# The attention and feed-forward part of a vision tower, with three groups of images in work in a round

## The edit

The attention and feed-forward function is rewritten without hardware loops. The tokens are loaded once and stay in SBUF. The two normalisations become one (centre, squares, one root with `(1 + EPS) / D` and `EPS * EPS`), its squares are taken by ScalarE, gain and bias are applied by ScalarE as it copies the turned tile. A round works on three groups: the scores of one, the context of the group before it, the feed-forward part of the one before that; the last sums of a fourth fall in it too. Attention is turned in 128x128 pieces (two images at once) and values are made for two images by one product. GpSimd takes the multiply of the softmax, the router's product, the ties and the last sums. The attention tile stays a single buffer. Cut to its core, with `feed` for the third group:

```diff
+    tok = sb("tok2", [P, ROUNDS, TL, D])
+    xb, square = sb("xb", [P, 2, TL, D]), sb("square", [P, 2, TL, D])
-    att = sb("att", [P, HEADS, TL, S])
+    att = sb("att", [P, 2, 2 * TL, S])
...
+    def groups(r):
+        return [g if 0 <= g < ROUNDS else None for g in (r, r - 1, r - 2, r - 3)]
...
     @block.sync
+        def load_pos(g):
+            need(sp, added, 2 * g)
+            for hp in range(2):
+                sp.dma_start(pos_in[S * hp:S * hp + S].rearrange("t i a s -> t i (a s)"),
+                             scr_p[2 * TL * g:2 * TL * (g + 1), :, 2 * S * hp:2 * S * (hp + 1)]
+                             .rearrange("i t m -> t i m")).then_inc(pos_ld, 16)
...
     @block.tensor
+        for o in range(ROUNDS):
+            pe.wait_ge(a_x, o + 1)
+            need(pe, a_xtc, o - 1)
+            transposes(xb[:, o % 2], 4 * (o % 2), a_xt)
+            pe.wait_ge(a_xtc, o + 1)
+            need(pe, a_qc, o - 1)
...
-                for n in range(TL):
-                    for hd in range(HEADS):
-                        b = (6, 7, 0, 1, 2, 3, 4, 5)[n]
-                        m = pe.transpose(bk(b)[0:S, P * hd:P * (hd + 1)], att[:, hd, n, :], ident[:])
+            for n in range(4):
+                for hh in range(2):
+                    col = P * (2 * (n % 2) + hh)
+                    m = pe.transpose(bk((2 if half else 6) + n // 2)[:, col:col + P],
+                                     att[:, hh, 8 * half + 2 * n:8 * half + 2 * n + 2, :]
+                                     .rearrange("p i s -> p (i s)"), ident[:])
+            m.then_inc(at_mm, 1)
...
-                for n in range(2 * TL):
-                    b = (6, 7, 0, 1)[n // 4]
-                    m = mm(bk(b)[0:S, P * (n % 4):P * (n % 4 + 1)], x_t[:, S * n:S * (n + 1)], w_t[:, 3, :],
-                           start=True, stop=True)
+            for n in range(TL):
+                col = RT * g + P * n
+                m = mm(bk(2 + n // 4)[:, P * (n % 4):P * (n % 4 + 1)], xn[:, col:col + P], w_t[:, 3, :],
+                       start=True, stop=True)
+            m.then_inc(v_mm, 1)
...
-        rounds(None, 0)
-        with pe.Fori(1, ROUNDS) as o:
-            rounds(o - 1, o)
-        rounds(ROUNDS - 1, None)
+        for r in range(ROUNDS + 2):
+            # in order, where the group exists: queries(scores), keys(scores), turn_att(context, 0 and 1),
+            # scores_of(scores, 0 and 1), turn_x5(feed), context_of(context), hidden(feed, 0 and 1),
+            # turn_w(feed), output(context), values(scores), second(feed)
...
     @block.vector
+        for o in range(1, ROUNDS + 1):
+            if o < ROUNDS:
+                centre(o)
+            scaled(o - 1)
+            if o < ROUNDS:
+                variance(o)
...
+        for r in range(ROUNDS + 2):
+            # x5_of(feed), router(feed), shift(scores), compare(feed), residual(context), sums(scores),
+            # centre_x5(context), rank(feed), square_sums(context), coefficient(feed), variance_x5(context),
+            # bias_y2(feed)
...
+    @block.gpsimd
+        def normal(n):
+            pool.wait_ge(inv_r, n + 1)
+            att_v = att[:].rearrange("p a i s -> p (a i) s")
+            row = inverse[:].rearrange("p (n a) -> p n a", a=1).broadcast_to([P, 4 * TL, S])
+            g.tensor_tensor(att_v, att_v, row, ALU.mult).then_inc(att_n, 1)
+        for r in range(ROUNDS + 3):
+            # last_sums(last), route(feed), tie(feed), normal(scores)
...
     @block.scalar
+        def turned(o):
+            act.wait_ge(a_xt, o + 1)
+            f.activation(xn[0:D, RT * o:RT * (o + 1)], pair(2 * (o % 2))[0:D, :], ACT.Identity, bias=affine[:, 1:2],
+                         scale=affine[:, 0:1]).then_inc(a_xtc, 1)
...
+        for r in range(ROUNDS + 2):
+            # query_copy(scores), key_copy(scores), att_copy(context, 0 and 1), x5_copy(feed),
+            # context_copy(context), gelu(feed, 0 and 1), exponent(scores), value_copy(scores),
+            # square_x5(context), guess_x5(context)
```

More of the change, by code:

```diff
@@ L42 @@
 PIECE = 4 * 3 * 2 * C
-def wait_alone(engine, semaphore, value, passed):
-    engine.wait_ge(semaphore, value)
-    engine.sem_inc(passed, 1)
 def constants():
@@ L985, in sem, with need @@
         return ctx.enter_context(nc.semaphore(name))
+    def need(engine, semaphore, count):
+        if count > 0:
+            engine.wait_ge(semaphore, count)
     bank = [ctx.enter_context(nc.psum_tensor(f"pbank{i}", [P, 2, CH], F32)) for i in range(4)]
@@ L1051, in _ @@
[L1051 to L1056, removed]
+            sp.dma_start(br[:], a["L0_ffn_br"].rearrange("(a b) -> a b", a=1).broadcast_to([P, 1])).then_inc(s3_in, 16)
@@ L1062, in _ @@
             sp.wait_ge(p_out[n], 16 * (S // TL // 2))
[L1063 to L1082, removed]
+        def load_pos(g):
[4 more added lines that the diff above has]
+                             .rearrange("i t m -> t i m")).then_inc(pos_ld, 16)
+        load_pos(0)
+        for r in range(ROUNDS + 3):
+            sums = groups(r)[3]
+            if sums is not None:
+                sp.wait_ge(res, sums + 1)
+                sp.dma_start(out_v[:, sums * TL:(sums + 1) * TL, :], xa[:]).then_inc(out_st, 16)
+            if r + 1 < ROUNDS:
+                load_pos(r + 1)
+        sp.wait_ge(out_st, ROUNDS * 16)
     @block.tensor
@@ new lines, in keys, with turn_att @@
+        def keys(g):
+            need(pe, y2b, g - 2)
+            for n in range(2):
+                m = mm(bk(n), w_t[:, 2, :], xn[:, RT * g + CH * n:RT * g + CH * (n + 1)], start=True, stop=True)
+            m.then_inc(k_mm, 1)
+        def turn_att(g, half, scores):
+            if half == 0:
+                pe.wait_ge(att_n, g + 1)
+                need(pe, h4_r, g)
+            elif scores is not None:
+                pe.wait_ge(q_c, scores + 1)
+            else:
+                pe.wait_ge(v_c, g + 1)
+            for n in range(4):
[5 more added lines that the diff above has]
+            m.then_inc(at_mm, 1)
@@ new lines, in scores_of @@
+        def scores_of(g, half):
+            if half == 0:
+                pe.wait_ge(q_c, g + 1)
+                pe.wait_ge(k_c, g + 1)
+                need(pe, cmp, 4 * (g - 2))
+            for i in range(TL):
+                img = TL * half + i
+                cols = slice(S * img, S * img + S)
+                for hh in range(2):
+                    for hp in range(2):
+                        r = slice(HP * (2 * hp + hh), HP * (2 * hp + hh + 1))
+                        m = mm(bk((0 if half else 4) + hh)[S * hp:S * hp + S, S * i:S * i + S], q[r, cols], k[r, cols],
+                               start=True, stop=True)
+            m.then_inc(sc_mm, 1)
@@ new lines, in turn_x5, with context_of @@
+        def turn_x5(g, context):
+            pe.wait_ge(x5_r, g + 1)
+            if context is not None:
+                pe.wait_ge(at_c, 2 * context + 1)
+            transposes(x5, 6, x5t_mm)
+        def context_of(g, scores):
+            pe.wait_ge(at_c, 2 * g + 2)
+            pe.wait_ge(v_c, g + 1)
+            if scores is not None:
+                pe.wait_ge(added, 2 * scores + 1)
+            else:
+                need(pe, cmp, 4 * (g - 1))
+            for n in range(TL):
+                for hh in range(2):
+                    for hp in range(2):
+                        for i in range(2):
+                            head = 2 * hp + hh
+                            m = mm(bk(4 + i)[HP * head:HP * (head + 1), S * n:S * n + S],
+                                   val[S * i:S * i + S, n, HP * head:HP * (head + 1)],
+                                   att_t[S * i:S * i + S, n, hh, S * hp:S * hp + S], start=True, stop=True)
+            m.then_inc(ctx_mm, 1)
@@ new lines, in hidden, with turn_w @@
+        def hidden(g, half, scores):
+            if half == 0:
+                pe.wait_ge(x5t_c, g + 1)
+            elif scores is not None:
+                pe.wait_ge(added, 2 * scores + 2)
+            else:
+                need(pe, y2b, g)
+            for c in range(2):
+                m = mm(bk((0 if half else 2) + c), w1[:, P * half:P * (half + 1)], x5_t[:, CH * c:CH * (c + 1)],
+                       start=True, stop=True)
+            m.then_inc(hid_mm, 1)
+        def turn_w(g, context):
+            pe.wait_ge(w_ready, g + 1)
+            if context is not None:
+                pe.wait_ge(ctx_c, context + 1)
+            else:
+                need(pe, cmp, 4 * g)
+            for n in range(TL):
+                m = pe.transpose(bk(4 + n // 4)[:, P * (n % 4):P * (n % 4 + 1)], w[:, n:n + 1].broadcast_to([P, P]),
+                                 ident[:])
+            m.then_inc(wt_mm, 1)
@@ new lines, in second @@
+        def second(g):
+            pe.wait_ge(hid_c, 2 * g + 2)
+            for n in range(TL):
+                for c in range(2):
+                    m = mm(bk(0)[:, D * n:D * (n + 1)], hid[:, c, P * n:P * (n + 1)], w2[:, c, :],
```

(223 more changed lines are left out.)

420 lines of the change are left out of this document (135 added, 285 removed).

## The computation

```python
h = h + attn(_layernorm(h))          # attn begins with a second layer norm, with gain and bias
h = h + ffn(_layernorm(h))

# attn: 4 heads of 16, relative positions
scores = (einsum('bhtd,bhsd->bhts', q + u_bias, k) + einsum('bhtd,tshd->bhts', q + v_bias, pos)) / sqrt(16)
ctx = einsum('bhts,bhsd->bhtd', softmax(scores), v)
return ctx @ Wo.T + bo

# ffn: only the best 31 of 64 tokens of an image, ranked by a router weight
weights = x @ wr + br
sel_idx = top_k(weights, 32)[1][:, :31]
y = (gelu(x[sel] @ w1 + b1) @ w2 + b2) * weights[sel]
return scatter(y) + x
```

## Baseline

| | before |
|---|---|
| median of the runs | 5441.36 us |
| the profiled execution's own time / its span | 5448.84 us / 5447.1 us |
| TensorE busy (share of span) | 4383.3 us (80%) |
| VectorE busy | 3009.9 us (55%) |
| ScalarE busy | 3198.1 us (59%) |
| GpSimd busy | 576.2 us (11%) |
| mean granted TensorE clock | 0.831 of full speed |
| first load of the changed part issued | 4831.11 us |
| first normalisation step | 4844.07 us |
| first position product | 4939.71 us |
| first add of position scores in the rounds | 4981.73 us |
| length of a steady round | 58.0 us |

### Profiler output for the unedited kernel

How to read it: one execution, slowest core, us unless ns; L and a number is a source line. 1 busy time by engine, 2 the same in 40 slices (tenths; PEclk the granted TensorE clock), 3 DMA queues, 4 the chain that set the end, 5 groups by cost and what they waited for, 6 DMA issues and landing times. The chain is left out here.

```text
span 5447.1 us, 197095 instructions
## 1 busy us (share of the span) xinstructions
PE 4383.3 (80%) x92266; PEld 2030.9 (37%) x92266; DVE 3009.9 (55%) x2938; ACT 3198.1 (59%) x2536; POOL 576.2 (11%) x164
## 2 busy tenths in 40 slices
PE   6778777888888888888888888888888888856776
PEld 1334343322344443222444442222444433215555
DVE  6777776223777764225677672227666752245554
ACT  4445455777555557776555568775555668743222
POOL 1111111001111111001111110001111110000000
PEclk8778788998788888998888889987888889967555
DMA  2333333100333332001323331002333320002100
GB/s 48 121 118 105 107 98 106 44 7 13 83 109 95 98 102 76 12 7 36 110 81 96 110 89 55 10 8 78 84 103 101 85 85 29 3 19 83 35 23 16
DMA packets 372350, 366.17 MB, mean 67 GB/s; under 512 B 248942, under 2 KB 307694, under 8 KB 370158
## 3 DMA queue, kind: packets, MB, share of 16 engines
q1 hardware_dynamic: 371566, 353.94, 22.6%
HBM read 246.89 MB, written 106.95 MB: 65 GB/s over the span
## 5 line engine op out<-in xcount | busy, mean ns | idle before, releaser
L836 POOL TENSOR_TENSOR xsq<-h 128x2048 f32<-128x2048 f32 x160 | 576.0, 3600 | 4163.9 <-ACT h L848 4163.9
L848 ACT ACTIVATE h<-ps,cb 128x2048 f32<-128x2048 f32 x320 | 630.8, 1971 | 490.6 <-PE ps L463 449.3
L706 DVE TENSOR_TENSOR h<-ps,h 128x1024 f32<-128x1024 f32 x640 | 738.6, 1217 | 239.2 <-PE ps L483 239.2
L738 DVE STREAM_TRANSPOSE hturn<-h 128x2048 f32<-128x2048 f32 x256 | 590.7, 2307 | 401.5 <-PE ps L522 250.0
L860 ACT ACTIVATE h<-h,bet,gam 128x2048 f32<-128x2048 f32 x320 | 670.7, 2096 | 202.4 <-DVE h L706 202.4
L522 PE MATMUL ps<-hturn,dft_y 32*32 32x256 f32 x16384 | 630.5, 604 | 120.8 <-DVE hturn L738 80.7
L463 PEld LDWEIGHTS ps<-idft_y,zturn 28*64 28x64 f32 x32768 | 543.2, 193 | 378.4 <-issue 378.1
L463 PE MATMUL ps<-idft_y,zturn 28*64 28x64 f32 x32768 | 594.1, 297 | 71.1 <-issue 70.2
L889 ACT ACTIVATE xsq<-ps,b 128x1024 f32<-128x1024 f32 x512 | 541.7, 1109 | 45.1 <-PE ps L584 44.5
L596 PE MATMUL ps<-xsq,f 128*64 128x512 f32 x2048 | 502.3, 612 | 80.5 <-ACT hturn L899 55.7
L483 PE MATMUL ps<-rstd,selb 32*128 32x512 bf16 x1280 | 280.1, 467 | 284.5 <-DVE h L706 261.1
(11 more groups left out here) (152 smaller groups left out, 4231.0 us busy)
## 6 DMA issues: line engine op xcount, KB each, us to landing
mix_w<-scr_w SPq DMA_DIRECT2D x336, 384.0 KB, 4.3
scr_x<-xs SPq DMA_DIRECT2D x128, 288.0 KB, 3.6
xm<-scr_x SPq DMA_DIRECT2D x512, 72.0 KB, 2.2
scr_y<-ym SPq DMA_DIRECT2D x96, 384.0 KB, 5.8
yx<-scr_y SPq DMA_DIRECT2D x512, 72.0 KB
mix_w<-in_l_mix SPq DMA_DIRECT2D x48, 384.0 KB, 4.1
scr_w<-mix_w SPq DMA_DIRECT2D x48, 384.0 KB, 2.6
scr_p<-pos_s SPq DMA_DIRECT2D x8, 1024.0 KB, 3.9
```

The costliest lines, as they stand in the source:

```text
L706: v.tensor_tensor(hv, ps[:, 4 + 2 * (j % 2):6 + 2 * (j % 2), :], hv, ALU.mult).then_inc(z_done, 1)
L738: v.transpose(ht[:].rearrange("p a b c -> p (a b c)"), h[b][:, g, 2 * ip:2 * ip + 2].rearrange("p a w n -> p (a w n)")).then_inc(ht_done, 1)
L836: nc.gpsimd.tensor_tensor(sq, hv, hv, ALU.mult).then_inc(sq_half, 1)
L848: s.activation(h[b][:, g, :, w, :], ps[:, 0:4, :], ACT.Identity, bias=cb[:, k:k + 1]).then_inc(y_cp, 1)
```

## On the chip

The kernel now needs 4.4% less time.

The changed kernel takes 5203.7 us (median of four runs, 5199.45 to 5213.62), the kernel before 5443.62 us beside it: a ratio of 0.9558 with a 95% interval of 0.9538 to 0.9578, about 240 us less. The profiled execution of the changed kernel took 5213.62 us, its span is 5211.8 us.

The account below looks back on a forecast made before the run. After the tokenizer no engine was full; TensorE and one group's chain through all engines bound the rounds. From 5441 us, 211 (rounds) and 36 (normalisation) were taken off: about 5194, predicted 5195 us, between 5140 and 5270.

Parts of the forecast that it names:

- 211 us from the rounds: Attention and feed-forward rounds after the tokenizer: 250 us in all, against about 461 before.
- The ends of the range: Rounds: 38 us each at a clock that stays low give 5275 us; 22 us each at the high clock, 5150.
- the halves of a round overlap badly: Rounds before the change: one group's work chains through all engines; TensorE and that chain both bound the 58 us.
- Halved turns and value products: TensorE in a round: half as many turns (6.4 us to 3.3) and value products (7.1 to 3.6).
- The clock: TensorE in the rounds: above 80% busy, it should get more of the high clock, as the tokenizer does at 0.83.
- The chain of the single attention tile: Rounds: scores, adds, softmax, GpSimd's multiply and turns, about 22 us, which no round can undercut.
- Six full rounds of 27 us: Rounds with everything fed: 27 us each, 162 us together.
- Filling: Start of the rounds: fill 16 us, second round 25 us.
- draining: End of the rounds, after the six full ones: 24, 18 and 5 us.
- One normalisation: Input normalisation: 10.6 us per group falls to TensorE's 6.9 us at the low clock; with the lead about 36 us saved.
- GpSimd slowed beside VectorE: Rounds: GpSimd several times slower beside VectorE, ten rounds of 58 us, ending near 5540 us; chance of slower 0.03.
- Position loads in 512-byte pieces: Position loads of the changed part: said, with the unrolled code, to cost little.

## Looking back

### Why the prediction was right in the sum and wrong on the loop of a round

- *The time* was forecast at 5195 us (5140 to 5270) and came to 5203.7 us. The terms of its sum, 211 us from the rounds and 36 us from the normalisation, were measured as 202.4 and 37.4 us. The ends of the range do not follow from the working as it stands: six full rounds of 38 and of 22 us in place of 27 give 5260 and 5164 us, where it has 5275 and 5150, and ten rounds of 58 us give 5524 us, where it has 5540.
- *The main cause* of the gain is that the engines no longer wait for each other through one group's whole chain: more groups are in work, and each engine's queue holds their steps in turn. The prediction had said that the halves of a round overlap badly, and it is so: with one group in work at a time and the same instructions, a group took 62 us, longer than the 58.0 us a round before the change; with two groups 40.0 us; with three 27.7 us in steady rounds. Beyond the number of groups, the order of the queues counts: with two groups in work, TensorE's matmuls as many as before and GpSimd's steps back on VectorE, a group took 40.8 us where the kernel before, also with two, needed 58.0. So some 17 of the 30 us come without the smaller TensorE work, GpSimd's help or the third group, and some 12 us from the third group. The trace shows what the queues did: before, a group's scores stood behind nearly all of TensorE's work for the group before and began 36.6 us after the start of its turns; now they begin 3.0 us after it. What of the 17 us is due to VectorE's last 5.4 us of work, which were not put back, stays open; the hardware loop, not put back either, shows an idle time of 0.42 us at its turn.
- *Halved turns and value products* were counted first among what shortens a round, as 6.6 us at the low clock. With each of them issued twice in the changed kernel, a steady round grew only from 27.7 to 29.9 us and the median time from 5203.7 to 5216.8 us. This step was mis-sized: at a clock of 0.87 to 0.89 the work costs little more than half of that, and the value products are on no chain of waits of a steady round.
- *The clock* was expected to rise with TensorE's busy share, by the tokenizer's 0.83. It rose from 0.59 to 0.87 in steady rounds, TensorE being busy 90% of the time, and its busy time fell from 43.2 to 24.8 us. One group at a time, the same matmuls ran at 0.50 to 0.56 and took 41 us of TensorE in place of 24.8.
- *The chain of the single attention tile*, about 22 us (scores, softmax and turns of one group), was named as what a round cannot fall below, and 27 us was then taken for the round without a chain that gives 27. As a floor the 22 us were not touched (the shortest round measured is 24.0 us), but this chain is not what set the round. In the trace the tile's multiply ended 4.3 us before its turns began (5042.18 and 5046.49 us); the turns waited behind the keys, and the keys for VectorE to empty the bank of the second feed-forward product, which stands last in VectorE's queue behind a small step that waits for GpSimd. With this one emptying step moved ahead of two small ones, the steady round fell from 27.7 to 24.0 us: the keys came some 2 us earlier, and with 0.39 us of idle TensorE before them in place of 2.58 the clock stayed at 1.00. So the 27 us of the forecast was met by a loop that it had not seen, which is luck.
- *Six full rounds of 27 us* were 162 us in the sum; measured are 28.2, 27.9, 27.7, 27.9, 31.9 and 35.0, together 178.4 us. This is the term that left the forecast short, by 16 us: the clock fell to 0.76 and 0.60 in the last two. Filling (13.7 and 24.4 us, forecast 16 and 25) and draining (21.7 and 24.8 us, forecast 47 together) held. Why the clock fell there is not settled, and it is not the same in each kernel: with each turn and value product issued twice the full rounds stayed between 28.4 and 30.3 us, and with the emptying step moved ahead of the coefficient step alone the last two took 28.1 and 27.1 us.
- *One normalisation*, forecast at 6.9 us a group by a product, a turn and a copy in turn, took 6.78 us a group by the same three, at a clock of 0.50.
- *GpSimd slowed beside VectorE*, the rival, came in small form and mostly on the other engine: its multiply took 3.94 us in place of 3.62, while a VectorE step of 128x8 elements took 2.19 us in place of 0.17. With the multiply back on VectorE the kernel took 5203.54 us (5190.98 to 5220.67), no different within that spread.
- *Position loads in 512-byte pieces*, said to cost little, took 8.17 us in place of 5.76 once, at the start, and stand in no later wait of the chain but that one.

### What to carry to other kernels

When engines hand a group's work on from one to the next and none is full, issue steps of several groups alternately in each engine's queue, and order each queue so that what frees a bank for another engine stands ahead of what only waits: here the third group was worth 12 us a round, moving one emptying step ahead of two small ones 3.6 us, halving turns and value products about 2. When work moves to GpSimd, look in the trace for VectorE steps that grow beside it: here a step with two inputs in SBUF and a tensor_scalar with one were both held. And price TensorE's work at the clock that the new schedule will get, not at that of the old one.

### What the runs showed of the hardware

A VectorE step can be held until a GpSimd instruction ends. The coefficient step reads two tiles in SBUF and took 2.19 us in place of 0.16, until GpSimd's multiply was done; the sums over the ranks beside the same multiply, with one input, took 0.67 us. The Trainium skill, in "SBUF — State Buffer", section "Who interferes with whom", says that a VectorE instruction with two SBUF inputs contends with a GpSimd instruction that reads SBUF, and that whoever holds the shared ports keeps them for the whole instruction; the trace agrees, with the end of the one step at 5042.19 us and of the other at 5042.18. The variance step, a tensor_scalar from and to SBUF, waited in the same way when it came first (2.08 us in place of 0.16). The same section names tensor_scalar among the operations that can use both ports when their operands fit; these rows agree with it.

TensorE's granted clock did not rise at once with dense work. In the kernel before, TensorE worked without a gap from 5240.0 to about 5257.6 us, in a steady round; its clock stayed at 0.50 (1.2 GHz) all that time, and 1.00 was granted only in the stretch from 5263 us. These stretches of the kernel before, with TensorE alone (length, busy time, clock, DMA share, GB/s):

```profile
5240.00:5244.00 4.00, 4.00 (x17) 0.50 0.00 0
5244.00:5251.00 7.00, 7.00 (x11) 0.50 0.00 0
5251.00:5258.00 7.00, 6.60 (x31) 0.50 0.00 0
5258.00:5263.00 5.00, 3.29 (x20) 0.53 0.00 0
5263.00:5269.00 6.00, 5.20 (x137) 1.00 0.00 0
```
